# Two mixture-of-experts feed-forwards around a recurrent attention, on one core: the last seven slots of tokens in halves of 128, the routing steps in another order, and 20 extra products in the drain of the attention

## The chip, the core and the metric

The kernel runs on one core of one Trainium2 chip. A core has five engines that run side by side and wait for each other through semaphores: PE (TensorE, matrix products), DVE (VectorE), ACT (ScalarE), POOL (GpSimd) and SP (SyncE, which issues transfers here). The metric is the device time of one execution in microseconds (us), as the median of several runs. The profile is one execution of the same program, taken by the hardware profiler.

## The reference, cut to what matters

Tokens are (8, 512, 256), so 4096 tokens of 256 numbers. The layer is a feed-forward, an attention, and a second feed-forward, each added to its input:

```python
x = x + 0.5 * _L0_ffn_ref(_layernorm(x), ...)
x = x + _L0_attn_ref(_layernorm(x), ...)
x = x + 0.5 * _L0_ffn_ref(_layernorm(x), ...)
```

The feed-forward is one shared expert that sees all tokens, and 8 experts of which each token takes its best 2:

```python
shared_out = jnp.einsum('tsh,shd->td', jax.nn.silu(sg) * su, sw2)
logits = xf @ router_w.T + experts_bias
rw, sel = jax.lax.top_k(logits, K)                      # K = 2 of E = 8
rw = jax.nn.softmax(rw, axis=-1)
cw = (jax.nn.one_hot(sel, E) * rw[..., None]).sum(axis=1)
eo = jax.nn.silu(einsum('td,edh->teh', xf, w1)) * einsum('td,edh->teh', xf, w3)
moe_out = jnp.einsum('te,teh,ehd->td', cw, eo, w2)      # D = 256, H = 512
```

The attention is a recurrence over time: 16 heads of 16 states each, whose 16 by 17 gates per token come out of a softmax, `new = A_t @ state + u_t`. The change touches its last stretch alone.

## The kernel before

**Precision.** Every number enters PE as two float16 parts, high and low, so a product of two matrices is three products of parts (high by high, high by low, low by high).

**Items.** A feed-forward (`ffn`, run twice, as `f1` and `f2`) works in items of ITEM = 256 tokens. There are 16 shared items, which take their tokens in order, and SPARSE = 39 sparse items (slots of 256 places): 2 x 4096 pairs of a token and an expert fill at least 32 slots, and 8 experts can leave up to 7 more partly filled. All 39 are always computed, whatever is in them. `f1` runs `early` = 12 shared items, then the 39 sparse ones, then 4 shared ones; `f2` runs 8, 39 and 8.

**One item on PE** is, in this order: `up` of half 0 of the hidden width (24 products of 128x128 weights with 256 tokens, L546), 8 transposes of the next item's rows (L472), `down` of half 0 of the item before (12 products, L561), `up` of half 1 (24) and `down` of half 1 of the item before (12). In between, for each half: ACT takes silu (L741), DVE multiplies (L972), ACT rounds to the high part (L748), DVE makes the low part (L978). In a sparse item the weights stand at an address that a register holds, which PE loads from `experts_of_tiles` (`load_expert`).

**Sparse rows.** POOL gathers a slot's rows from DRAM with two indirect transfers of 128 rows (L1073), up to GATHER_AHEAD = 5 slots ahead but never before the buffer of the slot two before it is transposed, and scatters its results with two more (L1080). ACT copies the result out of PSUM for that (`y_stage`, L769).

**Routing** runs on DVE inside the first shared items. `best_logits` (L869, L872) and `best_experts` (L877) pick the two experts, `members` (L882 to L887) makes the 0/1 matrix that PE turns into ranks (`ranks`, L509 and L510), `counts`, `slots`, `tiles` and `places` (L901 to L937) give each token its slot, `one_hots` (L945, L947) makes four groups of matrices that PE multiplies (`tokens_of_slots`, L517) to get the list of tokens by slot, and `decode` (L954 to L965) writes that list (`tok_ok`) and the list for the scatter (`pos_ok`). Before, they stand in DVE's code between the halves of items 0 to 6; PE asks for the ranks between items 1 and 2, and for the four groups behind items 5 and 6. Each engine runs its code in the order written; there is no other scheduler.

**Weights.** In `f1` the weights of the 8 experts are scaled and rounded on ACT (L54, L59) and their low parts made on POOL (L65), 24 parts, two in each of the 12 early items; the last six pass through two small buffers that DVE's routing also uses. The first sparse item waits for all of them. POOL stops before part 9 until the routing's last product is done (`inv_ok`).

**The drain of the attention.** Behind its last full iteration the attention still finishes its last tokens (`out_transpose`, `out_product` on PE; `out_columns`, `output` on ACT), while the rows for `f2` are normalised and put through the router: for n = 0 to 15 PE does `products(n)` (L214, 12 products with 8 columns) and `rows_turned(n + 2)` (L204, 8 transposes). `by_act` is 8.

## Time and profile before

| | us |
|---|---|
| median of 3 runs | 1924.82 |
| the 3 runs | 1924.46, 1924.82, 1926.60 |
| the profiled execution, its own time | 1926.45 |
| of it the span from the first to the last instruction | 1924.4 |

The span holds 42825 instructions. `f1` goes from 0 to about 610 us, the attention from there to about 1419, and `f2` from there to the end. In the rows further down, an instruction's row gives its start, its busy time (of all that are merged in the row, `x24` being 24 of them), engine, line, operation and operands as out<-in, and in square brackets how long the engine was idle before it and whose work ended that. The busy time of a run of products is longer than the distance to the next row, since products overlap: rates are read from the starts. A row that begins with a stretch A:B gives its length and then the busy time (and the number of instructions) of PE, PEld (PE's weight loads), DVE, ACT and POOL in this order, then PE's granted clock as a share of full speed, the share of the DMA engines that is busy, and GB/s. The names are those of buffers in the program: `work` holds the rows and hidden values, `gate_weights` and `expert_weights` are reused for much else than their names say.

### The profile page before, as it was taken

Reading aid. Unit: us, or ns where it says so; the run is one execution under the profiler, and the core shown is the slowest. Engines: PE = TensorE matmul, PEld = TensorE weight load, DVE = VectorE, ACT = ScalarE, POOL = GpSimd, SP = SyncE. Lnnn points to the kernel's source line nnn. Section 1 sums busy time; section 2 is a strip of 40 time slices with the busy share of each in tenths; the row PEclk is TensorE's granted clock in tenths of the full one; section 3 lists DMA queues with packets and bytes.
Section 4 is the critical chain, followed back from the end, with each engine's and each line's share of the span. In section 5 each row is a group of like instructions: output and inputs, shape, how many; then the busy total and the mean of one; then the engine's idle time right before and its main releaser. Section 6 shows DMA issues by size and latency. Waiting matters only on the chain. (4 is left out here: it accounts for less than half of the span.)

```text
span 1924.4 us, 42825 instructions
## 1 busy us (share of the span) xinstructions
PE 1625.3 (84%) x14384; PEld 1268.6 (66%) x14385; DVE 1277.3 (66%) x3983; ACT 853.0 (44%) x1592; POOL 907.9 (47%) x1253
## 2 busy tenths in 40 slices
PE   2788799999993788888888888887369899999996
PEld 2576699998972445555555555554258699989995
DVE  6687333333359389999999999999957433333356
ACT  3765444444433434444444444443544344444442
POOL 1325344444412467777777777777300244444410
PEclk9998899999995899999999999999569899999998
DMA  9601222222236388999989999899352121221236
GB/s 181 225 1 36 81 98 93 95 95 88 87 100 196 86 222 228 234 225 228 218 228 232 231 225 225 221 232 230 70 184 102 34 64 62 65 65 62 57 103 178
DMA packets 208505, 273.65 MB, mean 142 GB/s; under 512 B 78896, under 2 KB 185904, under 8 KB 204016
## 3 DMA queue, kind: packets, MB, share of 16 engines
q1 hardware_dynamic: 191744, 226.00, 44.8%
q0 software_dynamic: 16624, 45.91, 7.7%
q8 instruction: 76, 1.25, 0.3%
q14 instruction: 61, 0.50, 0.1%
HBM read 149.70 MB, written 122.16 MB: 141 GB/s over the span
## 5 line engine op out<-in xcount | busy, mean ns | idle before, releaser
L546 PE MATMUL psum<-work,expert_weights 128*128 128x256 f16 x5280 | 629.1, 277 | 21.9 <-POOL expert_weights L65 9.8
L546 PEld LDWEIGHTS psum<-work,expert_weights 128*128 (+1 forms) x5280 | 523.2, 99 | 92.9 <-issue 14.4
L1304 PE MATMUL psum<-gate_weights,work 128*128 128x272 f16 (+1 forms) x3840 | 481.6, 270 | 7.0 <-POOL work L1585 3.7
L972 DVE SCALAR_TENSOR_TENSOR work<-work,psum 128x512 f32<-128x512 f32 x220 | 151.0, 686 | 377.7 <-ACT work L741 377.3
L1304 PEld LDWEIGHTS psum<-gate_weights,work 128*128 128x128 f16 x3840 | 314.7, 98 | 120.7 <-issue 62.8
L1073 POOL DMA_INDIRECT work<-token_rows,tokens_of_slots x156 | 152.8, 979 | 386.0 <-PE psum L472 256.7
L561 PE MATMUL psum<-expert_weights,work 128*128 (+1 forms) x2640 | 325.2, 273 | 2.1 <-DVE work L978 2.1
L741 ACT ACTIVATE work<-psum 128x512 f32<-128x512 f32 x220 | 130.8, 595 | 352.9 <-PE psum L546 352.3
L978 DVE TENSOR_TENSOR work<-work 128x512 f16<-128x512 f32 x220 | 163.8, 744 | 168.8 <-ACT work L748 168.8
L561 PEld LDWEIGHTS psum<-expert_weights,work 128*128 128x128 f16 x2640 | 253.4, 98 | 31.5 <-issue 1.8
L1469 ACT ACTIVATE expert_weights<-psum 128x544 f32<-128x544 f32 x256 | 159.5, 623 | 202.4 <-PE psum L1337 202.4
L1656 DVE TENSOR_REDUCE work<-psum 128x16 bf16<-128x272 f32 x512 | 220.3, 430 | 28.0 <-PE psum L1304 28.0
L1720 DVE TENSOR_REDUCE psum<-expert_weights 128x16 f32<-128x272 f32 x512 | 227.2, 444 | 16.7
L1563 POOL TENSOR_TENSOR work<-expert_weights 128x512 f32<-128x512 f32 x128 | 169.3, 1323 | 101.9 <-ACT expert_weights L1469 101.9
L748 ACT ACTIVATE work<-work 128x512 f16<-128x512 f32 x220 | 138.5, 629 | 170.6 <-DVE work L972 170.5
L1715 DVE TENSOR_TENSOR expert_weights<-expert_weights,psum 128x256 f32<-128x256 f32 x512 | 209.4, 409 | 4.4 <-DMA expert_weights<-gates 4.4
L1080 POOL DMA_INDIRECT expert_outputs<-gate_weights,places_of_slots x156 | 154.8, 992 | 96.2 <-ACT gate_weights L769 51.6
L1566 POOL TENSOR_TENSOR work<-work 128x256 f32<-128x256 f32 (+2 forms) x384 | 183.3, 477 | 30.1
L1474 ACT ACTIVATE work<-psum 32x128 bf16<-32x128 bf16 x256 | 67.6, 264 | 197.8 <-PE psum L1331 197.7
L1331 PE MATMUL psum<-work 128*32 128x128 bf16 x256 | 58.8, 230 | 92.1 <-DVE work L1656 92.1
L1331 PEld LDWEIGHTS psum<-work 128*32 128x32 bf16 x256 | 23.7, 92 | 164.3 <-DVE work L1656 161.6
L1679 DVE RECIPROCAL expert_weights<-expert_weights 128x16 f32<-128x16 f32 x512 | 124.2, 243 | 0.0
(179 smaller groups left out, 1495.6 us busy)
## 6 DMA issues: line engine op xcount, KB each, us to landing
gates<-expert_weights SPq DMA_DIRECT2D x128, 576.0 KB, 6.5
expert_weights<-gates SPq DMA_DIRECT2D x128, 576.0 KB, 7.4
work<-expert_outputs SPq DMA_DIRECT2D x64, 256.0 KB, 3.3
expert_weights<-in_w SPq DMA_DIRECT2D x18, 512.0 KB, 10.5
split_weights<-expert_weights SPq DMA_DIRECT2D x18, 512.0 KB, 2.7
expert_weights<-split_weights SPq DMA_DIRECT2D x1, 9216.0 KB, 36.7
token_rows<-gate_weights SPq DMA_DIRECT2D x2, 4096.0 KB, 14.6
expert_weights<-in_W_a POOLq DMA_DIRECT2D x17, 256.0 KB, 4.5
```

The lines of the kernel that those rows point to most:

```text
L546: last = pe.matmul(ps[:, h, c * ITEM:(c + 1) * ITEM], g.wf[:, bass.ds(wbase + off, P)], xt[par][:, lx, k], start=(i == 0), stop=(i == 5))
L561: last = pe.matmul(yp[:, par, s * D:(s + 1) * D], hb[2 * par + h][:, lh, c, s * P:(s + 1) * P], g.wf[:, bass.ds(wbase + off, D)], start=(h ...
L978: dve.tensor_tensor(hb[2 * par + h][:, 1].rearrange("p c t -> p (c t)"), hid[h], hb[2 * par + h][:, 0].rearrange("p c t -> p (c t)"), ALU. ...
L1073: pool.indirect_dma_start(rows[n % 2][:, s * D:(s + 1) * D], None, g.xn_dram, bass.IndirectOffsetOnAxis(ap=g.tok[:, c:c + 1], axis=0)).the ...
L1080: pool.indirect_dma_start(g.outs, bass.IndirectOffsetOnAxis(ap=g.place[:, c:c + 1], axis=0), yst[n % 2][:, s * D:(s + 1) * D], None).then_ ...
L1304: last = pe.matmul(out, left[:, l, k], right[r][:, k], start=(i == 0), stop=(i == 5))
L1469: act.activation(gate[par][:, 2 * j:2 * j + 2, 0:GATE], lp[r][:, :, 0:GATE], ACT.Exp, scale=1.0 / WS).then_inc(ex_ok, 1)
L1563: pool.tensor_tensor(t4, e[:, :, :, 1:9], e[:, :, :, 9:17], ALU.add).then_inc(tr, 1)
L1566: pool.tensor_tensor(tree[:, :, 0:wd], tree[:, :, 0:wd], tree[:, :, wd:2 * wd], ALU.add).then_inc(tr, 1)
L1656: dve.tensor_reduce(mx[r][:, h % 2 * M:h % 2 * M + M], lp[r][:, h % 2, 0:GATE].rearrange("p (i j) -> p i j", j=M + 1), AX.X, ALU.max).then ...
L1715: dve.tensor_tensor(rows[:, :, 1:], rows[:, :, 1:], prev.unsqueeze(1).broadcast_to((P, M, M)), ALU.mult).then_inc(sc, 1)
L1720: dve.tensor_reduce(dots, rows, AX.X, ALU.add).then_inc(sc, 1)
```

## The change

Three things are changed; what is computed stays the same.

1. **Halves.** The 39 slots become WHOLE = 32 slots of 256 places and HALVES = 7 of 128. Each expert's tokens fill whole slots, and what is left over goes into one more whole slot if it is more than 128 tokens, into a half if it is 128 or fewer. For the seven halves `up`, silu, the multiplication and the two parts run on 128 tokens (`width`), `down` has 6 products instead of 12 in each half of the hidden width, there are 4 transposes instead of 8, and one gather and one scatter instead of two. Places by slot (SLOT_TILES) go from 78 to 71. `counts`, `slots` and `tiles` get ten more small operations on DVE to find the places, counting all.
2. **Orders.** `best_logits`, `best_experts` and `members` stand ahead of item 0 on DVE, and `ranks` between items 0 and 1 on PE; the other routing steps move up so that the last group and `decode` are in item 5 instead of 6, and PE's `tokens_of_slots` behind items 4 and 5. POOL stops before part 7 instead of 9. In the drain the last `out_transpose` and `out_product` go from n = 7 and 8 to n = 9 and 10, ACT's `out_columns` and `output` from n = 7 and 8 to n = 9 and 11.
3. **Products of constants.** `keep_clock` adds 20 products of the identity with the shared weights, 128x128 by 256 columns, into a PSUM bank that nobody reads: three behind each of n = 11 to 14 in the drain and eight behind n = 15.

```diff
-SPARSE = 2 * BATCH * TIME // ITEM + NE - 1
+WHOLE = 2 * BATCH * TIME // ITEM
+HALVES = NE - 1
+SPARSE = WHOLE + HALVES
+RANKS = SPARSE + 1 + HALVES
...
-SLOT_TILES = SPARSE * ITEM // P
+SLOT_TILES = 2 * WHOLE + HALVES
...
+        def transfers(n):
+
+            return 2 * 16 * (min(n, WHOLE + n % 2) // 2) + 16 * (max(n - WHOLE, 0) // 2)
+
+        def columns_of(n):
+
+            return range(2 * n, 2 * n + 2) if n < WHOLE else range(WHOLE + n, WHOLE + n + 1)
...
-                        for s in range(2):
+                        for s in range(tiles):
...
-                                last = pe.matmul(ps[:, h, c * ITEM:(c + 1) * ITEM], g.wf[:, bass.ds(wbase + off, P)],
-                                                 xt[par][:, lx, k], start=(i == 0), stop=(i == 5))
+                                last = pe.matmul(ps[:, h, c * ITEM:c * ITEM + width], g.wf[:, bass.ds(wbase + off, P)],
+                                                 xt[par][:, lx, k, 0:width], start=(i == 0), stop=(i == 5))
...
-                        for s in range(2):
+                        for s in range(width // P):
...
             item(0, 0, ws, None, lambda: shared_rows(1, 1), nothing)
+            ranks()
             item(1, 1, ws, ws, lambda: shared_rows(2, 2), nothing)
-            ranks()
             item(2, 0, ws, ws, lambda: shared_rows(3, 3), nothing)
             for n in range(3, 7):
                 item(n, n % 2, ws, ws, lambda: shared_rows(n + 1, n + 1), lambda: pe.wait_ge(y_sh, n - 2))
-                if n >= 5:
-                    tokens_of_slots(2 * (n - 5))
-                    tokens_of_slots(2 * (n - 5) + 1)
+                if n in (4, 5):
+                    tokens_of_slots(2 * (n - 4))
+                    tokens_of_slots(2 * (n - 4) + 1)
...
+                item(early + m, 1, cur, before, half_of_even, lambda: pe.wait_ge(y_sp, m - 2), P, P)
+                item(early + m + 1, 0, expert(0), cur, half_of_odd, lambda: pe.wait_ge(y_sp, m - 1), P, P)
...
+                then(dve.tensor_scalar(whole_end, ntile, float(ITEM), None, ALU.mult))
+                then(dve.tensor_tensor(odd, count, whole_end, ALU.is_gt))
+                then(dve.tensor_tensor_scan(odd_end, odd, prod[:, 0:NE], 0.0, ALU.add, ALU.add))
+                then(dve.scalar_tensor_tensor(out=move, in0=tend, scalar=2.0, in1=odd_end, op0=ALU.mult, op1=ALU.add))
+                then(dve.tensor_scalar(move, move, -float(P), float(P * SLOT_TILES), ALU.mult, ALU.add))
...
+                then(dve.tensor_tensor(beyond3, slot3, whole_end.unsqueeze(1).broadcast_to((P, TILES, NE)), ALU.is_ge))
+                then(dve.tensor_tensor(beyond3, beyond3, move.unsqueeze(1).broadcast_to((P, TILES, NE)), ALU.mult))
...
+                then(dve.tensor_tensor(slot_of, slot_of, beyond, ALU.add))
...
-            item(0, 0, None, (best_logits, best_experts))
-            item(1, 1, 0, (members, None))
-            item(2, 0, 1, (shares, counts))
-            item(3, 1, 2, (slots, tiles))
+            best_logits()
+            best_experts()
+            members()
+            item(0, 0, None)
+            item(1, 1, 0, (counts, slots))
             places()
-            item(4, 0, 3, (lambda: one_hots(0), lambda: one_hots(1)))
-            item(5, 1, 4, (None, lambda: one_hots(2)))
-            item(6, 0, 5, (lambda: one_hots(3), decode))
+            item(2, 0, 1, (tiles, shares))
+            item(3, 1, 2, (lambda: one_hots(0), lambda: one_hots(1)))
+            item(4, 0, 3, (None, lambda: one_hots(2)))
+            item(5, 1, 4, (lambda: one_hots(3), decode))
+            item(6, 0, 5)
             item(7, 1, 6)
...
-                    if i == 9:
+                    if i == 7:
...
-                if n == by_act - 1:
+                if n == by_act + 1:
                     pe.wait_ge(o_sb, last - LAG_A + 1)
                     out_transpose(last, turned_slot(last - LAG_O))
-                if n == by_act:
+                if n == by_act + 2:
                     pe.wait_ge(ot_full, last - LAG_A + 2)
                     out_product(last + 1, product_slot(last + 1 - LAG_A))
+                if n > by_act + 2:
+                    keep_clock(pe, g, 8 if n == SHARED - 1 else 3)
 
         @block.scalar
         def _(act):
...
-                if n == by_act - 1:
+                if n == by_act + 1:
                     out_columns(k + 1, turned_slot(k + 1))
-                if n == by_act:
+                if n == by_act + 3:
                     output(k + 1, product_slot(k + 1))
 
...
+def keep_clock(pe, g, n):
+
+    for _ in range(n):
+        pe.matmul(g.psum[:, 1, 0:256], g.ident16, g.wf[:, NE * WEXP:NE * WEXP + 256], start=True, stop=True)
```

How the instructions stand, first around the ranks at the start of `f2`, on PE before (L546 `up`, L472 transposes, L561 `down`, L509 and L510 the ranks):

```order
L546 MATMUL psum<-work,expert_weights 128x256 x48
L472 MATMUL psum<-identity,gate_weights 128x128 x8
L561 MATMUL psum<-expert_weights,work 128x256 x12
L546 MATMUL psum<-work,expert_weights 128x256 x24
L561 MATMUL psum<-expert_weights,work 128x256 x12
L509 MATMUL psum<-gate_weights,before 128x256
L510 MATMUL psum<-gate_weights,ones 128x256
L546 MATMUL psum<-work,expert_weights 128x256 x24
```

and on PE now (L496, L575, L590, L533 and L534 are the same in this order):

```order
L496 MATMUL psum<-identity,gate_weights 128x128 x8
L575 MATMUL psum<-work,expert_weights 128x256 x24
L533 MATMUL psum<-gate_weights,before 128x256
L534 MATMUL psum<-gate_weights,ones 128x256
L575 MATMUL psum<-work,expert_weights 128x256 x24
L496 MATMUL psum<-identity,gate_weights 128x128 x8
L590 MATMUL psum<-expert_weights,work 128x256 x12
```

The ranks moved from behind item 1 to ahead of it.

On DVE at the same place before (L972 and L978 belong to the items, the rest to the routing):

```order
L807 UNCONDITIONAL_BRANCH
L972 SCALAR_TENSOR_TENSOR work<-work,psum 128x512
L978 TENSOR_TENSOR work<-work 128x512
L869 SCALAR_TENSOR_TENSOR work<-psum,router_bias 128x256
L872 MAX work<-work 128x8 x32
L972 SCALAR_TENSOR_TENSOR work<-work,psum 128x512
L978 TENSOR_TENSOR work<-work 128x512
L877 MAX_INDEX gate_weights<-work 128x8 x32
L879 TENSOR_TENSOR gate_weights<-work 128x32
```

and now (L1042 and L1049 belong to the items):

```order
L865 UNCONDITIONAL_BRANCH
L927 SCALAR_TENSOR_TENSOR work<-psum,router_bias 128x256
L930 MAX work<-work 128x8 x32
L935 MAX_INDEX gate_weights<-work 128x8 x32
L937 TENSOR_TENSOR work<-work 128x32
L940 CAST gate_weights<-gate_weights 128x64
L943 TENSOR_TENSOR work<-iota,gate_weights 128x256 x2
L945 TENSOR_TENSOR gate_weights<-work 128x256
L1042 SCALAR_TENSOR_TENSOR work<-work,psum 128x512
L1049 TENSOR_TENSOR work<-work 128x512
```

The steps up to `members` moved ahead of the first multiplication of item 0.

The end of the drain on PE before (L204 the transposes, L214 the router's products, L472 and L546 already `f2`):

```order
L204 MATMUL psum<-identity,gate_weights 128x128 x8
L214 MATMUL psum<-router_weights,work 128x8 x12
L204 MATMUL psum<-identity,gate_weights 128x128 x8
L214 MATMUL psum<-router_weights,work 128x8 x24
L1155 UNCONDITIONAL_BRANCH
L465 UNCONDITIONAL_BRANCH
L472 MATMUL psum<-identity,gate_weights 128x128 x8
L546 MATMUL psum<-work,expert_weights 128x256 x24
```

and now (L212, L222, L496 and L575 are the same; L1830 is `keep_clock`):

```order
L212 MATMUL psum<-identity,gate_weights 128x128 x8
L1830 MATMUL psum<-expert_weights,identity 128x256 x3
L222 MATMUL psum<-router_weights,work 128x8 x12
L1830 MATMUL psum<-expert_weights,identity 128x256 x3
L222 MATMUL psum<-router_weights,work 128x8 x12
L1830 MATMUL psum<-expert_weights,identity 128x256 x8
L1229 UNCONDITIONAL_BRANCH
L489 UNCONDITIONAL_BRANCH
L496 MATMUL psum<-identity,gate_weights 128x128 x8
L575 MATMUL psum<-work,expert_weights 128x256 x24
```

Behind each step from n = 11 stand products of constants, and eight of them between the last product of the router and the transposes for item 0 of `f2`.

A half on PE now, from the loop over the halves, the first rows of an `up` (L575) and a whole `down` (L590) (ISA and REGISTER_ALU rows are work on registers, mostly the weights' address; the weight loads, one for each product, are not listed):

```order
L568 ISA
L575 ISA
L575 MATMUL psum<-work,expert_weights 128x128
L575 ISA
L575 MATMUL psum<-work,expert_weights 128x128 x2
L575 ISA
...
L698 REGISTER_ALU
L583 ISA
L590 ISA
L590 MATMUL psum<-expert_weights,work 128x256
L590 ISA
L590 MATMUL psum<-expert_weights,work 128x256 x2
L590 ISA
L590 MATMUL psum<-expert_weights,work 128x256
L590 ISA
L590 MATMUL psum<-expert_weights,work 128x256 x2
```

The products of `up` have 128 columns instead of 256; their number and that of the address computations is that of a whole slot. `down` has 6 instead of 12.

## Rows read from the trace of the kernel before

**Rows 1.** the page, busy time of the engines: time, share, instructions.

```profile
PE 1625.3 (84%) x14384; PEld 1268.6 (66%) x14385; DVE 1277.3 (66%) x3983; ACT 853.0 (44%) x1592; POOL 907.9 (47%) x1253
```

**Rows 2.** one stretch of `f1`'s sparse items, busy time by engine, granted clock, transfers.

```profile
240.00:540.00 300.00, 300.00 (x2895) 270.12 (x2893) 99.40 (x144) 136.16 (x217) 137.15 (x140) 1.00 0.27 90
```

**Rows 3.** timeline of PE in the same stretch, one whole item (columns as told above).

```profile
403.84 2.79 PE L546 MATMUL psum<-work,expert_weights 128*128 128x256 f16 x24
...
406.46 0.61 PE L472 MATMUL psum<-identity,work 128*128 128x128 f16 x8
...
406.91 1.48 PE L561 MATMUL psum<-expert_weights,work 128*128 x12
...
412.15 2.78 PE L546 MATMUL psum<-work,expert_weights 128*128 128x256 f16 x24
```

**Rows 4.** timeline of PE, attention: products of 128 columns and the row behind.

```profile
1011.78 0.84 PE L1304 MATMUL psum<-gate_weights,work 128*128 128x128 f16 x12
...
1012.56 0.40 PE L1337 MATMUL psum<-work 32*128 32x272 bf16 x2
```

**Rows 5.** the page, costliest groups: gathers and scatters of POOL, mean ns of one.

```profile
L1073 POOL DMA_INDIRECT work<-token_rows,tokens_of_slots x156 | 152.8, 979 | 386.0 <-PE psum L472 256.7
...
L1080 POOL DMA_INDIRECT expert_outputs<-gate_weights,places_of_slots x156 | 154.8, 992 | 96.2 <-ACT gate_weights L769 51.6
```

**Rows 6.** timeline of DVE, the routing of `f2`.

```profile
1427.21 0.69 DVE L972 SCALAR_TENSOR_TENSOR work<-work,psum 128x512 f32<-128x512 f32 x1 [10.82 <-ACT work L741]
...
1429.25 0.42 DVE L869 SCALAR_TENSOR_TENSOR work<-psum,router_bias 128x256 f32<-128x256 f32 x1
...
1438.60 0.68 DVE L972 SCALAR_TENSOR_TENSOR work<-work,psum 128x512 f32<-128x512 f32 x1
...
1440.59 0.21 DVE L882 CAST gate_weights<-gate_weights 128x64 f32<-128x64 uint32 x1
...
1442.09 0.68 DVE L972 SCALAR_TENSOR_TENSOR work<-work,psum 128x512 f32<-128x512 f32 x1
...
1448.94 0.69 DVE L972 SCALAR_TENSOR_TENSOR work<-work,psum 128x512 f32<-128x512 f32 x1 [4.17 <-ACT work L741]
...
1497.38 1.45 DVE L947 TENSOR_TENSOR gate_weights<-lanes,gate_weights 128x1248 f16<-128x1248 f16 x1
```

**Rows 7.** timeline of PE, the routing of `f2` and the first sparse item.

```profile
1442.23 0.28 PE L509 MATMUL psum<-gate_weights,before 128*128 128x256 f16 x1 [4.32 <-DVE gate_weights L887]
...
1499.90 5.09 PE L546 MATMUL psum<-work,expert_weights 128*128 128x256 f16 x24
...
1507.23 0.62 PE L472 MATMUL psum<-identity,work 128*128 128x128 f16 x8 [2.24 <-DMA work<-token_rows,tokens_of_slots]
...
1514.59 2.78 PE L546 MATMUL psum<-work,expert_weights 128*128 128x256 f16 x24
```

**Rows 8.** timelines of PE and DVE, the routing of `f1`.

```profile
66.39 0.48 PE L491 MATMUL psum<-router_weights,work 128*128 128x8 f16 x12 [0.82 <-ACT work L683]
...
74.90 0.69 DVE L972 SCALAR_TENSOR_TENSOR work<-work,psum 128x512 f32<-128x512 f32 x1 [10.71 <-ACT work L741]
...
96.75 0.69 DVE L972 SCALAR_TENSOR_TENSOR work<-work,psum 128x512 f32<-128x512 f32 x1 [3.28 <-ACT work L741]
...
152.86 1.45 DVE L947 TENSOR_TENSOR gate_weights<-lanes,gate_weights 128x1248 f16<-128x1248 f16 x1
...
168.01 2.79 PE L546 MATMUL psum<-work,expert_weights 128*128 128x256 f16 x24 [2.02 <-DVE work L972]
...
211.30 4.28 PE L546 MATMUL psum<-work,expert_weights 128*128 128x256 f16 x24 [9.85 <-POOL expert_weights L65]
```

**Rows 9.** the drain of the attention: a stretch, and PE at its end.

```profile
1410.00:1421.50 11.50, 5.50 (x80) 4.91 (x80) 4.35 (x13) 5.56 (x9) 0.00 (x0) 0.50 0.11 35
...
1418.60 0.48 PE L214 MATMUL psum<-router_weights,work 128*128 128x8 f16 x12 [0.81 <-ACT work L229]
...
1421.53 5.01 PE L546 MATMUL psum<-work,expert_weights 128*128 128x256 f16 x24 [1.12 <-ACT work L733]
```

More of the change, by code:

```diff
@@ L466, in _, with transposes @@
         def _(pe):
[L467 removed]
+            def transposes(src, bank, done, tiles=2):
                 for l in range(2):
                     for k in range(KD):
[L471 removed]
+                        for s in range(tiles):
                             last = pe.transpose(bank[:, l, k, s * P:(s + 1) * P], src((s * 2 + l) * D + k * P), g.ident16)
@@ L1018, in _ @@
                 item(b + 1, 0, None)
+            item(early + WHOLE - 1, 1, None)
+            for n in range(WHOLE, SPARSE):
+                item(early + n, n % 2, None, width=P)
             def combine(t):
```

179 lines of the change are left out of this document (109 added, 70 removed).

## The prediction, made before the changed kernel ran

> **What bounds the kernel now.** I read first the page's list of busy times [rows 1]: PE is busy for 84% of the span, far more than any other engine, so PE is the engine to look at; the question is which of its time is full and which is waiting. A stretch of the sparse items says it [rows 2]: in 300 us PE is busy for 300.00 at granted clock 1.00, and DVE, ACT and POOL for 99.40, 136.16 and 137.15. PE alone sets the pace there; whatever is taken from its products comes off the end. The timeline of one whole item [rows 3] gives its price: 412.15 - 403.84 = 8.31 us, of which the 8 transposes take 406.91 - 406.46 = 0.45 and the other 72 products (8.31 - 0.45) / 72 = 0.109 each, 256 columns at full clock with nothing between. 300 / 8.31 is 36.1 items, so an item costs ACT 3.77, DVE 2.75 and POOL 3.80.
>
> The second place is the routing inside the first shared items [rows 6 to 8], where the bound changes: PE waits for DVE, the ranks alone 4.32 us, and starts the item behind the last group of matrices at a halved clock (24 products in 5.09 instead of 2.62). There DVE's code sets the end. The third is the drain of the attention [rows 9], where PE is busy for 5.50 of 11.50 us at granted clock 0.50, in short runs, each waiting for ACT or DVE.
>
> **Part 1, the halves.** A half keeps 48 products of `up` with 128 columns instead of 256, 12 of `down` instead of 24 with 256 columns as before, and 4 transposes instead of 8. What does a product of 128 columns take? The attention has 12 in a row [rows 4]: busy 0.84, of which the last 0.17 overlap what follows (as 2.79 busy against 2.62 to the next start in [rows 3]), so 0.67 / 12 = 0.056 each; to the start of the row behind it is 0.78, 0.065 each. The transposes, also 128 columns with a weight load each, take 0.45 / 8 = 0.056. I take 0.056. A half then costs 48 x 0.056 + 12 x 0.109 + 4 x 0.056 = 2.69 + 1.31 + 0.22 = 4.22, and saves 4.09. There are 7 in each of two feed-forwards: 14 x 4.09 = **57.2 us**.
>
> What could be late instead? Even if nothing became shorter for them, ACT's 3.77 and DVE's 2.75 per item fit into 4.22; they shrink too, since the tiles have half the columns. POOL goes from four indirect transfers to two, some 2.0 us [rows 5]. The steps from silu to the low part follow each other and are asked for one whole item later. So I cost the cover at nothing; if a wait of 0.5 us opened in each half, it would be 7 us in all. The bounds of this term: above, nothing lower than 0.056 is in the trace; below, 0.093 for a product, which is a weight load's mean busy time (270.12 / 2893, [rows 2]), if loads could not run beside the shorter products. Then a half costs 48 x 0.093 + 1.31 + 0.37 = 6.14 and the term is 14 x 2.17 = 30.4. I stay near 0.056, since two separate rows show it for just such pairs.
>
> Beside this row stands a rule that speaks against it. The Trainium skill, "TensorE: Matmul & The Clock Gate", section "Back-to-back issue gap", says that in a real stream of weight loads and products with 128 columns a product takes about 81 ns, and that the shorter figure is that of a product alone. The trace disagrees for 12 in a row [rows 4]; a run of 24 it does not show. By the page's figure the term would be some 40 us (an estimate); it is the first rival below.
>
> **Part 2, the routing in `f2`.** Before, DVE begins its part with the first multiplication at 1427.21, after 10.82 us of idleness, and ends the fourth group at 1497.38 + 1.45 = 1498.83 [rows 6]: 71.6 us. Now `best_logits` to `members` use that idle time. They cost 1442.09 - 1429.25 = 12.84, less two multiplications with their low parts that stand among them (one is 1440.59 - 1438.60 = 1.99): 8.9. They can start when the router's last product is done, before at 1418.60 + 0.48 = 1419.1 [rows 9], now about 1.0 later (part 4), at 1420.1, and end at 1429.0, some 1.8 after item 0's first multiplication started before; PE's start is later as well, so nearly nothing is lost there. The length now: 71.6, less item 6's own work, which no longer stands ahead of the last group (2 x 1.99 and an addition of 0.6: 4.6), less the idle time of 4.17 that late ranks caused [rows 6], plus 2.4 for the ten new operations (seven or so at 0.2, three on 256 elements at 0.4 as L869, less a tenth of the four L947, whose places go from 78 to 71), plus 1.0 because the steps now meet ACT's waits elsewhere: 66.2. DVE is through at 1486.3 instead of 1498.8. Then PE: before it took 1499.90 - 1498.83 = 1.07 to the next item and was at the first sparse `up` at 1514.59 [rows 7], with one item, a cold start and a wait of 2.24 for gathered rows between. Now two items lie between: 1486.3 + 1.1 + 2 x 8.31 + 2.5 for the cold start = 1506.5, and the gather, issued an item earlier, is hidden. Gain **8.0 us**; between 4 (steps that stretch) and 11.
>
> **The routing in `f1`** is the same with POOL's work beside it [rows 8]. Before: 74.90 to 152.86 + 1.45 = 154.31, 79.4 us. Now from 66.39 + 0.48 = 66.9, and 79.4 - 4.6 - 3.28 + 2.4 = 73.9 later, so 140.8. Before, the next `up` but one item began at 168.01, 13.7 after; now one item more lies between: 140.8 + 13.7 + 8.3 = 162.8, a gain of 5.2. PE's wait of 9.85 for the last weights at 211.30 stays: ACT makes the last six parts in items 9 to 11, so that chain moves with the items and not against them. That POOL stops at part 7 takes two of its pieces out of DVE's way and hands them to a time when POOL is idle; nothing. Gain **5.0 us**, between 1 and 8.
>
> **Part 3, the moved steps of the drain.** They decide in which step ACT waits. But the last tiles' statistics need the last `output`, which is now three steps later, and the last rows need these. A step is 20 products; 80 in 11.50 us are four [rows 9], 2.9 a step. I take 0, within 3 either way.
>
> **Part 4, the 20 products of constants.** Twelve stand ahead of the router's last product, eight behind it and ahead of item 0. In the drain's clock a product of 256 columns takes 5.01 / 24 = 0.209 [rows 9], 12 of them 2.5; most falls into time in which PE waits for ACT anyway (0.81 before the last product alone). I take 1.0 for what delays DVE's start; it is in part 2. The eight delay item 0 by up to 1.7. What they can bring is item 0's first `up` at full clock, 2.4 less. Both hardly count, for DVE's 8.9 us of routing end where item 0's silu is ready, early or late.
>
> **The sum.** 57.2 + 8.0 + 5.0 = 70.2. Against the profiled execution's own time, 1926.45 - 70.2 = 1856.3; that execution was 1.6 above the median of the runs (1924.82), so the median comes to 1854.6, **1855 us**.
>
> **The rivals.**
>
> A. *Products of 128 columns in a long stream do not reach 0.056.* For it: rows 4 show 12 in a row and an `up` has 24, with a computed address before two of three products. Against: the transposes' 0.056 in the same stream. Price: 0.079, the middle of 0.065 and 0.093; a half saves 48 x 0.030 + 1.31 + 0.13 = 2.9, in all 40.6: 1924.8 - 40.6 - 13.0 = 1871. Chance 0.15.
>
> B. *The routing gives nothing*, because what it gives DVE is eaten by its new steps and by waits for ACT, and `f1` waits for its weights anyway. For it: the 9.85. Against: DVE's idle 10.8 and 10.7 are really there. 1924.8 - 57.2 = 1867.6. Chance 0.11.
>
> C. *A product costs 0.109 whatever its columns.* Then the halves do not do what they say; they save only 12 products and 4 transposes, 1.5 each, 21.5 in all: 1924.8 - 21.5 - 13.0 = 1890. Against it stand rows 3 and 4. Chance 0.03.
>
> D. *Slower: PE runs out of instructions.* A half has 128 loads and products and some 47 works on registers, 175 instructions in code that is new and run once or twice, where the whole slots run in a loop. Whole items prove a supply of one in 40 ns (210 in 8.31). The change loses from 9.24 us for a half on (8.31 and a fourteenth of 13.0), one in 53 ns; at 60 ns a half takes 10.5, 14 x 2.2 - 13.0 = +17.7: 1942. Against: the attention is straight code too and got 24 in 0.78. Chance 0.03.
>
> **How the numbers follow.** The forecast has 0.68, with a range of its own from 1847 (both routings near their upper ends and a drain that gains a little: 78 us in all) to 1863 (both near their lower ends: 62). B and A lie at 1868 and 1871; taking them in, the range is 1847 to 1874, which leaves out C, D and the far side of A. A measurement of this kernel can tell 0.2%, some 4 us. All cases but D are faster by far more: faster 0.96, same 0.01, slower 0.03.
>
> **What would show it.** In the profile after: 24 products of 128 columns of `up` in 1.34 us and a half item in 4.2; ranks of `f2` with no wait before them, DVE's routing starting straight behind the router's last product, at about 1386 on a time scale that is 34 us earlier by then (28.6 of halves and 5 of routing), and the first sparse `up` of `f2` at about 1472; the products of constants inside PE's idle time. The prediction is wrong if a half takes more than 5 us, if PE shows new idle time before `down` in the halves, or if the last group of matrices in `f2` ends less than 60 or more than 72 us after the router's last product.

## The result and the profile after

| | median, us | runs | ratio to before, 95% interval | profiled run, us | its span, us | clock |
|---|---|---|---|---|---|---|
| before | 1925.39 | 1924.46 to 1926.6 | 1 | 1926.45 | 1924.4 | 0.947 |
| after | 1876.65 | 1874.83 to 1878.21 | 0.9746 [0.9729, 0.9763] | 1875.15 | 1873.3 | 0.952 |

The change makes the kernel 2.5% faster, some 49 us. The prediction was 1855 with a range up to 1874: the sign was right, but a third of the gain is missing, and the time lies above the range. The page's list of busy times, against [rows 1]:

```profile
PE 1581.1 (84%) x14180; PEld 1225.6 (65%) x14181; DVE 1268.6 (68%) x4003; ACT 834.4 (45%) x1592; POOL 881.0 (47%) x1227
```

PE has 44.2 us less of busy time, and 51.1 us of the span are gone. The timeline of PE in the halves of `f1` says what is missing. Columns as before: start, busy, engine, line, operation, and in brackets the idle time ahead and what ended it.

```profile
473.98 1.50 PE L575 MATMUL psum<-work,expert_weights 128*128 128x128 f16 x24
475.32 0.39 PE L496 MATMUL psum<-identity,work 128*128 128x128 f16 x4
...
481.83 0.84 PE L590 MATMUL psum<-expert_weights,work 128*128 x6 [0.42 <-issue]
482.51 2.09 PE L575 MATMUL psum<-work,expert_weights 128*128 128x128 f16 x24
...
487.43 0.38 PE L496 MATMUL psum<-identity,work 128*128 128x128 f16 x4
488.67 0.92 PE L590 MATMUL psum<-expert_weights,work 128*128 x6 [0.85 <-issue]
...
502.45 0.84 PE L590 MATMUL psum<-expert_weights,work 128*128 x6 [1.01 <-issue]
...
514.27 0.61 PE L496 MATMUL psum<-identity,gate_weights 128*128 128x128 f16 x8
...
517.69 2.56 PE L575 MATMUL psum<-work,expert_weights 128*128 128x256 f16 x22
```

And the waits in this stretch (what waited for what: us in all, times, longest), PE's two:

```profile
PE psum L590 <- issue: 2.9, 5, 1.0
...
PE psum L575 <- DVE work L1042: 0.4, 1, 0.4
```

The first `up`s do what was forecast: 24 products of 128 columns from 473.98 to the transposes at 475.32, in 1.34. From 482.51 on an `up` is busy for 2.0 to 2.3, but for the last one at 515.37 with 1.80, and idle time called issue, five times and 2.9 us in all, stands before the `down` behind the transposes. The four halves between the transposes at 487.43, in the third half, and at 514.27, in the seventh, take 6.71 each on the mean; the same four in `f2` take 6.44. The seven slots take 517.69 - 473.98 = 43.71. The prediction had 4.22 for a half.

The routing is the other part. DVE and PE in `f2`, against [rows 6, 7]:

```profile
1397.52 0.42 DVE L927 SCALAR_TENSOR_TENSOR work<-psum,router_bias 128x256 f32<-128x256 f32 x1 [3.88 <-PEq L1229]
...
1461.42 1.33 DVE L1017 TENSOR_TENSOR gate_weights<-lanes,gate_weights 128x1136 f16<-128x1136 f16 x1
```

```profile
1395.88 0.46 PE L222 MATMUL psum<-router_weights,work 128*128 128x8 f16 x12 [0.16 <-ACT work L237]
...
1399.24 2.79 PE L575 MATMUL psum<-work,expert_weights 128*128 128x256 f16 x24 [1.12 <-ACT work L786]
...
1406.54 0.28 PE L533 MATMUL psum<-gate_weights,before 128*128 128x256 f16 x1 [1.44 <-DVE gate_weights L945]
...
1462.81 1.14 PE L541 MATMUL psum<-gate_weights,work 128*128 128x71 f16 x16 [6.14 <-DVE gate_weights L1017]
1463.76 3.92 PE L575 MATMUL psum<-work,expert_weights 128*128 128x256 f16 x24
...
1475.82 0.61 PE L496 MATMUL psum<-identity,work 128*128 128x128 f16 x8
...
1481.51 2.78 PE L575 MATMUL psum<-work,expert_weights 128*128 128x256 f16 x24
```

And `f1`, against [rows 8]:

```profile
139.82 1.33 DVE L1017 TENSOR_TENSOR gate_weights<-lanes,gate_weights 128x1136 f16<-128x1136 f16 x1
```

```profile
64.77 0.48 PE L515 MATMUL psum<-router_weights,work 128*128 128x8 f16 x12 [0.81 <-ACT work L735]
...
206.88 4.29 PE L575 MATMUL psum<-work,expert_weights 128*128 128x256 f16 x24 [8.27 <-issue]
```

One more pair of rows is needed to split the gain: PE's first row behind the wait between `f1` and the attention, before and after.

```profile
634.51 0.66 PE L1297 MATMUL psum<-identity,work 128*128 128x128 f32 x2 [26.76 <-ACT work L1449]
```

```profile
613.59 0.66 PE L1371 MATMUL psum<-identity,work 128*128 128x128 f32 x2 [26.75 <-ACT work L1525]
```

With these rows the 51.1 us of the span fall into five stretches:

| stretch | before | after | gain | forecast |
|---|---|---|---|---|
| start to the first sparse `up` of `f1` | 211.30 | 206.88 | 4.4 | 5.0 |
| from there to the attention | 423.2 | 406.7 | 16.5 | 28.6 |
| attention, to the router's last product | 784.1 | 782.3 | 1.8 | 0 |
| from there to the first sparse `up` of `f2` | 96.0 | 85.6 | 10.4 | 8.0 |
| from there to the end | 409.8 | 391.8 | 18.0 | 28.6 |

The halves bring 34.5 instead of 57.2. The 1.8 of the attention is chance as far as the runs show: the kernels below have this stretch at 782.9 to 784.4, with the new places of its last steps and with the old ones, and before stands within that range. Each of these numbers is one profiled run.

### The profile page after: what moved, and what is told of

It is laid out like the page before. It is cut to its first block and busy times, and to the rows that moved or that the text cites. A ratio compares the mean times of both kernels' runs of the same rounds, so it can differ in the third digit from the quotient of the medians.

```text
span 1873.3 us, 42273 instructions
## 1 busy us (share of the span) xinstructions
PE 1581.1 (84%) x14180; PEld 1225.6 (65%) x14181; DVE 1268.6 (68%) x4003; ACT 834.4 (45%) x1592; POOL 881.0 (47%) x1227
## 3 DMA queue, kind: packets, MB, share of 16 engines
q8 instruction: 81, 1.33, 0.3%
## 5 line engine op out<-in xcount | busy, mean ns | idle before, releaser
L575 PE MATMUL psum<-work,expert_weights 128*128 128x256 f16 (+1 forms) x5280 | 601.8, 269 | 28.1 <-DVE work L1042 17.2
L575 PEld LDWEIGHTS psum<-work,expert_weights 128*128 (+1 forms) x5280 | 500.6, 99 | 98.4 <-issue 21.9
L1042 DVE SCALAR_TENSOR_TENSOR work<-work,psum 128x512 f32<-128x512 f32 (+1 forms) x220 | 143.5, 652 | 342.4 <-ACT work L797 342.1
L1148 POOL DMA_INDIRECT work<-token_rows,tokens_of_slots x142 | 139.5, 983 | 370.8 <-PE psum L496 270.0
L590 PE MATMUL psum<-expert_weights,work 128*128 (+1 forms) x2472 | 306.5, 273 | 6.4 <-issue 4.8
L797 ACT ACTIVATE work<-psum 128x512 f32<-128x512 f32 (+1 forms) x220 | 124.9, 568 | 336.0 <-PE psum L575 335.6
L1049 DVE TENSOR_TENSOR work<-work 128x512 f16<-128x512 f32 (+1 forms) x220 | 158.5, 721 | 159.1 <-ACT work L804 159.1
L590 PEld LDWEIGHTS psum<-expert_weights,work 128*128 128x128 f16 x2472 | 235.4, 98 | 36.1 <-issue 7.7
L804 ACT ACTIVATE work<-work 128x512 f16<-128x512 f32 (+1 forms) x220 | 132.4, 602 | 162.1 <-DVE work L1042 162.0
L1154 POOL DMA_INDIRECT expert_outputs<-gate_weights,places_of_slots x142 | 140.8, 991 | 90.1 <-ACT gate_weights L826 49.8
```

The lines of the kernel that those rows point to most:

```text
L575: last = pe.matmul(ps[:, h, c * ITEM:c * ITEM + width], g.wf[:, bass.ds(wbase + off, P)], xt[par][:, lx, k, 0:width], start=(i == 0), stop ...
L590: last = pe.matmul(yp[:, par, s * D:(s + 1) * D], hb[2 * par + h][:, lh, c, s * P:(s + 1) * P], g.wf[:, bass.ds(wbase + off, D)], start=(h ...
L804: act.activation(chunks(hb[2 * par + h][:, 0].rearrange("p c t -> p (c t)"), width), chunks(hid[h], width), ACT.Copy).then_inc(h_hi, 1)
L1042: dve.scalar_tensor_tensor(out=chunks(hid[h], width), in0=chunks(hid[h], width), scalar=AS / WS, in1=chunks(up_[:, h], width), op0=ALU.mul ...
L1049: dve.tensor_tensor(low, chunks(hid[h], width), high, ALU.subtract).then_inc(h_lo, 1)
```

## The experiments

**Two theories.** T1: PE's sequencer sets the pace in the halves. By this is meant whatever works through PE's instructions in their order, the work on registers included, ahead of the products themselves. Before two of three products of `up`, and four of six of `down`, it computes the weights' address from the expert's number; with 256 columns it has time for that, with 128 not. T2, rival A of the prediction: the stream of weight loads and products of 128 columns is itself no faster than some 0.085.

**e1: constant addresses in the halves.**

```diff
-            before, cur = cur, expert(0)
+            before, cur = cur, 0
...
-                before, cur = expert(0), expert(1)
+                before, cur = 0, 0
...
-                    load_expert(m + 1, 0)
```

> The changed kernel, with the weights of the 14 half items read at a constant address (always expert 0's) and without the load of the expert's number in them; so the halves' part of the result is that of another expert, while products, shapes, waits and transfers are the same. In the changed kernel the first seven halves take 6.24 us each where 4.22 was predicted, an `up` 2.0 to 2.3 instead of 1.34, and PE shows 0.2 to 1.0 of idle time put down to issue before a `down`. Theory T1 (PE's instruction supply): per half some 40 computations of an address, the multiplication of the number and the load go, about 47 of 175 instructions; each `up` should take 1.34 to 1.5, the idle time put down to issue should vanish, a half should take 4.2 to 4.7, and the time should fall by 14 x 1.6 to 14 x 2.0, to some 1848 to 1854 us. Rival T2 (weight load and product of 128 columns simply cost 0.085 in a long stream, as rival A of the prediction has it): an `up` stays at 2.0 to 2.3 and the time at 1876.

Measured: 1855.79 us, 0.9631 [0.9615, 0.9647]. The timeline of PE:

```profile
476.16 1.50 PE L575 MATMUL psum<-work,expert_weights 128*128 128x128 f16 x24
...
483.90 1.50 PE L575 MATMUL psum<-work,expert_weights 128*128 128x128 f16 x24
485.24 0.82 PE L590 MATMUL psum<-expert_weights,work 128*128 128x256 f16 x6
...
488.12 1.50 PE L575 MATMUL psum<-work,expert_weights 128*128 128x128 f16 x24
...
504.09 0.61 PE L496 MATMUL psum<-identity,gate_weights 128*128 128x128 f16 x8
...
507.19 2.78 PE L575 MATMUL psum<-work,expert_weights 128*128 128x256 f16 x24
```

Every `up` takes 1.34 (483.90 to 485.24) and a half, from there to 488.12, 4.22; no idle time is left, and the seven slots take 507.19 - 476.16 = 31.03. Same products, same columns, same weight loads: T2 falls. The Trainium skill, "TensorE: Matmul & The Clock Gate", section "Back-to-back issue gap", has 81 ns for a product with 128 columns in a real stream; all 14 `up`s of these halves contradict it, with 1.34 / 24 = 0.056. That the changed kernel's `up`s come near 81 ns has another cause.

**e2: only `up` at a constant address.**

```diff
             def up(gi, par, h, wbase, width):
+                if width == P:
+                    wbase = 0
```

> The changed kernel, with only `up` of the halves at a constant address (expert 0's), `down` and the load of the expert's number as they are; the halves' part of the result is wrong by that. It takes 32 of the 40 address computations of a half away and leaves 8 and the load. T1: if all instructions of PE cost the same 36 ns (6.24 / 175), a half needs 143 of them, 5.1 us, and the time falls by some 15 us to 1861; if the computations cost more than a product's own entries, `up` takes 1.34 and the half is near 4.5, the time near 1852, unless the load holds it back. T2: no change, 1876.

Measured: 1853.13 us, 0.9624 [0.9605, 0.9643]. The halves are those of e1, 4.22 each, although the 8 computations of the `down`s and the load of the number are there. So not all instructions cost alike: at one price for all, 143 of them would have taken 5.1 us. And the load costs nothing by itself when the sequencer has time. The transposes in the third and the seventh half:

```profile
483.52 0.39 PE L496 MATMUL psum<-identity,work 128*128 128x128 f16 x4
...
500.38 0.61 PE L496 MATMUL psum<-identity,gate_weights 128*128 128x128 f16 x8
```

Four halves are 500.38 - 483.52 = 16.86, so 4.22 each on the mean.

**e3: registers, but no load.**

```diff
             def half_ahead(n):
                 half_rows(n)
-                load_expert(n, n % 2)
...
-                    load_expert(m + 1, 0)
...
-                    load_expert(m + 2, 1)
```

> The changed kernel, without the 14 loads of the expert's number in the halves: they go on with the numbers that the last whole slots had, still as registers with an address computation before two of three products; the halves' part of the result is wrong by that. It separates the load from the computations. If the load makes the idle time before `down` (0.42 to 1.01 behind the transposes), that idle time goes, each `up` stays at 2.0 to 2.3, and the half falls from 6.24 to 5.5 to 5.8: the time to 1866 to 1870. If that idle time is only the supply of instructions running empty over the four short transposes, it shrinks by one instruction's time and the time stays within 2 of 1876. T2 expects no change either, so this run says nothing on it.

Measured: 1871.4 us, 0.9719 [0.9699, 0.9738]. From the profile, with the transposes in the third and in the seventh half:

```profile
489.42 0.38 PE L496 MATMUL psum<-identity,work 128*128 128x128 f16 x4
...
490.41 2.09 PE L575 MATMUL psum<-work,expert_weights 128*128 128x128 f16 x24
...
513.38 0.61 PE L496 MATMUL psum<-identity,gate_weights 128*128 128x128 f16 x8
```

The idle time called issue is gone, the `up`s are still 2.0 to 2.3 busy. The four halves take (513.38 - 489.42) / 4 = 5.99, against 6.71 with the load. Where the sequencer is the bound, the load costs 0.7 us a half here. In `f2` the same four halves take 5.98 without it and 6.44 with it, so its price is 0.5 to 0.7.

**e8 and e9: fewer computations.** How much is one worth? e8 reads the first of the two matrices of `up` at a constant address, e9 only its first row block; both are without the load, as e3.

```diff
+                                base = 0 if width == P and o in (O1H, O1L) else wbase
-                                last = pe.matmul(ps[:, h, c * ITEM:c * ITEM + width], g.wf[:, bass.ds(wbase + off, P)],
+                                last = pe.matmul(ps[:, h, c * ITEM:c * ITEM + width], g.wf[:, bass.ds(base + off, P)],
```

In e9 the condition has `and k == 0` too.

> The changed kernel without the loads of the expert's number in the halves, and with the weights of the first matrix of `up` at a constant address (expert 0's), those of the second by register: 16 computations of an address are left in the two `up`s of a half, beside the 8 of its `down`s; the halves' part of the result is wrong by that. Measured so far: with 32 in the `up`s and no load a half takes 5.7 to 6.0 us, with none 4.22. If every one of PE's instructions costs the sequencer the same, 5.8 / 172 = 34 ns, 16 fewer give 5.8 - 0.54 = 5.3 for a half. If a computation costs more than a product's own entries, as 4.22 for the 140 instructions with constant `up` would have it (at most 30 ns each, so at least 45 ns for a computation), a half takes 5.0 or less. First half item to first shared item: 36 to 37 or 34 to 35 us, against 40.1 with all 32 and 31.0 with none.

> As the run before, but only the first row block of the first matrix is read at a constant address (expert 0's): 24 computations are left in the two `up`s of a half and 8 in its `down`s; no load of the number; the halves' part of the result is wrong by that. Measured so far: 40 computations 5.8 us for a half, 24 of them 4.22, PE's own pace. If a computation costs c and everything else of a half r, r + 40c = 5.8 and r + 24c is at most 4.22, so c is at least 0.099 and r at most 1.85. Then 32 computations give 5.05 for c = 0.10 and 4.7 for c = 0.14; about 36 or 34 us from the first half to the first shared item. A price of 34 ns for each instruction alike, which the last run already speaks against, would give 5.5.

Measured: e8 1854.28 us, 0.9628 [0.9601, 0.9656]; e9 1860.87 us, 0.9670 [0.9641, 0.9699]. PE in e8, then in e9, with the transposes in the third and the seventh half:

```profile
485.58 0.39 PE L496 MATMUL psum<-identity,work 128*128 128x128 f16 x4
...
502.47 0.61 PE L496 MATMUL psum<-identity,gate_weights 128*128 128x128 f16 x8
```

```profile
488.34 0.38 PE L496 MATMUL psum<-identity,work 128*128 128x128 f16 x4
...
496.96 1.79 PE L576 MATMUL psum<-work,expert_weights 128*128 128x128 f16 x24
...
508.24 0.61 PE L496 MATMUL psum<-identity,gate_weights 128*128 128x128 f16 x8
```

| computations in a half | 40 and the load | 40 (e3) | 32 (e9) | 24 (e8) | 8 and the load (e2) | 0 (e1) |
|---|---|---|---|---|---|---|
| us for a half, mean of four | 6.71 | 5.99 | 4.98 | 4.22 | 4.22 | 4.22 |

(The first, second and third mean hold one wait for DVE, of 0.41, 0.33 and 0.25, so at most 0.1 a half.) From e3 to e9 eight computations are worth 5.99 - 4.98 = 1.01, that is 0.127 each; in `f2`, with 5.98 and 4.99, 0.123. All the rest of a half costs the sequencer then 5.99 - 40 x 0.127 = 0.9 us, and e8 would need 0.9 + 24 x 0.127 = 3.9, under PE's own 4.22, as it shows. So a price of 34 ns for every instruction is refuted; a computed address costs 0.127, and by this line all 64 products and transposes with their weight loads 0.9 together. The line rests on two points, so the 0.9 is an estimate. The third point bounds it: in e8 all but the 24 computations can take 4.22 - 24 x 0.127 = 1.2 at most, if the times add up. Whether the computation itself takes this time, or the product that must wait for its result, these runs don't tell. Up to some 26 computations in 4.22 us are free.

**e5: a version without the bound.** DVE copies the next half's `up` weights to a fixed place, so that PE needs no computation for them in six of the seven halves. Nothing is left out.

```diff
+            def stage_weights(n, h, reg):
+                wbase = dve.snap(reg, min_val=0, max_val=NE - 1) * WEXP
+                src = g.wf[:, bass.ds(wbase, 4 * PART)].rearrange("p (j s c t) -> p j s c t", s=2, c=2, t=P)[:, :, h]
+                dve.tensor_copy(stage[h], src).then_inc(st_ok, 1)
...
+                wt = stage[h][:, off // HID, c] if from_stage else g.wf[:, bass.ds(wbase + off, P)]
```

Part 0 lies in columns 3072 to 4096 of `work`, part 1 in the halves of `hb` that the half items leave empty. DVE copies part h for the next slot as soon as PE is through `up` h of this one.

> A complete kernel: the changed one, in which DVE copies the `up` weights of the next half's expert to a fixed place (2 copies of 2048 columns of 16 bits per half, into parts of the work buffer that the halves leave empty), for the last six of the seven halves; PE's `up` then reads a constant address, and only `down` and the load of the number keep registers. DVE works 1.7 us in a half (four steps of 0.42), so it has 2.5 us for two copies. If T1 holds and a copy takes 0.6 to 1.2 us: a half takes 4.22, as in the run with `up` at a constant address, first half item to first shared item about 31 us instead of 43.7, and the time is 1852 to 1856, the best so far with nothing left out. If a copy goes at 1.17 ns per column (1.33 us for the 1136 columns of the comparison L1017), it takes 2.4 us, DVE needs 6.5 us per half, PE waits for it, and the time is 1876 to 1880. The 1.1 us or so that the copies delay silu's partner on DVE should cost nothing, since what they feed is asked for an item later.

Measured: 1853.25 us, 0.9628 [0.9612, 0.9644]. The best complete kernel, 23 us faster than the change. PE and DVE in one half:

```profile
485.46 1.50 PE L582 MATMUL psum<-work 128*128 128x128 f16 x24
486.80 0.82 PE L597 MATMUL psum<-expert_weights,work 128*128 x6
...
489.68 1.50 PE L582 MATMUL psum<-work 128*128 128x128 f16 x24
```

```profile
484.91 0.69 DVE L1068 COPY work<-expert_weights 128x2048 f16 x1
485.52 0.41 DVE L1049 SCALAR_TENSOR_TENSOR work<-work,psum 128x256 f32<-128x256 f32 x1
...
487.13 0.69 DVE L1068 COPY work<-expert_weights 128x2048 f16 x1 [0.29 <-PE psum L582]
```

And a stretch of 21.25 us in the halves of e5 (busy time and number of PE, weight loads, DVE, ACT, POOL; granted clock; transfers), below it one of 26.80 in those of the changed kernel:

```profile
481.25:502.50 21.25, 21.25 (x326) 20.58 (x325) 14.43 (x31) 11.90 (x31) 10.52 (x10) 1.00 0.30 106
```

```profile
482.50:509.30 26.80, 23.79 (x258) 18.26 (x257) 6.67 (x16) 9.19 (x24) 7.98 (x9) 1.00 0.24 84
```

PE is full, at a half in 4.22, and DVE goes from 25% busy to 68%. A copy of 2048 columns takes 0.69, 0.61 to the next start, and PE waits for none. The cheap end of the expectation was right; the dear one, 2.4 us, had been taken from a comparison (L1017), which takes 3.5 times as long for a column (1.33 / 1136 against 0.69 / 2048). The Trainium skill, "VectorE: DVE Perf Modes", section "The TRN2 errata — SBUF-src ops pay a fixed extra latency per instruction", gives 693 ns for a copy of 2048 bf16 columns; the trace agrees, with 0.69 for float16.

**e6: the orders without the halves.** The kernel before, with all the rest of the change.

```diff
-            item(0, 0, None, (best_logits, best_experts))
-            item(1, 1, 0, (members, None))
+            best_logits()
+            best_experts()
+            members()
+            item(0, 0, None)
...
```

> The kernel before with everything of the change but the halves: the new orders of the routing on PE, DVE and POOL, the moved steps of the drain and the 20 products of constants; 39 whole slots as before. It separates the routing's gain from that of the halves. The prediction had 13.0 for the routing. The trace of the changed kernel was read as 4.4 in `f1`, 10.4 in `f2` and 2.6 in between, in all some 17; the halves bring five to ten more operations of DVE, some 2.4 us in each routing, which are left out here. So 17 to 20 less than before, 1906 to 1908, if that reading is right, with the halves worth 30 to 32; if the routing's gain is really near 13 or below, 1912 or more, and the halves would be worth 35.

Measured: 1909.33 us, 0.9913 [0.9896, 0.9929]: 15.7 less than before, by the interval between 13.7 and 20.0, so it falls between the two expectations. The prediction's 13.0 and twice 2.4 for the operations that e6 doesn't have, 17.8, lie in the interval. PE's router product and first sparse `up` in `f1`:

```profile
65.93 0.48 PE L491 MATMUL psum<-router_weights,work 128*128 128x8 f16 x12 [0.81 <-ACT work L683]
...
205.19 5.30 PE L546 MATMUL psum<-work,expert_weights 128*128 128x256 f16 x24 [9.21 <-issue]
```

From one to the other it takes 139.3, the changed kernel 206.88 - 64.77 = 142.1: the new operations for the halves cost 2.9 in `f1`, where 2.4 was forecast. (Part of it comes back: the first sparse `up` is busy for 5.30 in e6 and for 4.29 in the changed kernel, and e6 takes 425.6 from there to the attention, 2.4 more than before. What the rest of that is stays open.) The step to halves, these operations included, is then worth 1909.33 - 1876.65 = 32.7 as the change has it, and 1909.33 - 1853.25 = 56.1 with e5. In e5's trace the two stretches from the first sparse `up` on, the second and the fifth of the table above, are 28.9 and 29.7 shorter than before, 58.6. The prediction's term, 57.2, is what halves are worth when PE can run at its own pace.

**e4 and e7: the drain.** e4 takes the 20 products of constants away, e7 also puts the moved steps back.

```diff
-                if n > by_act + 2:
-                    keep_clock(pe, g, 8 if n == SHARED - 1 else 3)
```

> The changed kernel without the 20 products of constants in the drain of the attention. In the changed kernel the clock rose at about 1394, before item 0 of the second feed-forward, whose first `up` takes 2.79 where before it took 5.01; and DVE's routing waits until PE has left the block, with the last 8 of these products in it. If these products are what raised the clock: item 0's first `up` is back near 5, the end 1 to 2.5 us later (the drain is shorter by up to 1.0): 1877 to 1879. If the moved steps of the drain did it, or if the routing on DVE ends item 0 anyway: within 0.5 of 1876.65, or a little faster, as DVE could start some 1 us sooner.

> The changed kernel with the two steps of the drain back in their old places and without the 20 products of constants. The run without the products alone was at 1877.32 against 1876.65, no difference. If the moved steps are worth what the trace's 2.6 us between the two feed-forwards suggest, 1878 to 1880; if they are worth nothing, as the prediction had it, 1876 to 1877. In both cases item 0's first `up` is at the halved clock, near 5 us.

Measured: e4 1877.32 us, 0.9747 [0.9731, 0.9763]; e7 1878.86 us, 0.9755 [0.9736, 0.9775]. The intervals of both overlap with that of the changed kernel. The router's last product, item 0's first `up` and the first sparse `up`, in e4 and in e7:

```profile
1398.37 0.48 PE L222 MATMUL psum<-router_weights,work 128*128 128x8 f16 x12 [0.81 <-ACT work L237]
...
1401.31 4.37 PE L575 MATMUL psum<-work,expert_weights 128*128 128x256 f16 x24 [1.12 <-ACT work L786]
...
1483.99 2.78 PE L575 MATMUL psum<-work,expert_weights 128*128 128x256 f16 x24
```

```profile
1397.61 0.48 PE L222 MATMUL psum<-router_weights,work 128*128 128x8 f16 x12 [0.82 <-ACT work L237]
...
1400.54 5.30 PE L575 MATMUL psum<-work,expert_weights 128*128 128x256 f16 x24 [1.12 <-ACT work L786]
...
1484.62 2.78 PE L575 MATMUL psum<-work,expert_weights 128*128 128x256 f16 x24
```

Stretches in item 0's first `up`, changed kernel and e4, with the granted clock as the third number from the end:

```profile
1399.30:1402.00 2.70, 2.70 (x27) 2.42 (x28) 2.67 (x41) 1.19 (x1) 0.00 (x0) 1.00 1.04 347
```

```profile
1401.40:1404.00 2.60, 2.60 (x13) 1.85 (x14) 2.57 (x39) 1.15 (x1) 0.00 (x0) 0.50 1.05 349
```

The constants do raise the granted clock ahead of item 0, from 0.50 to 1.00 (1.2 to 2.4 GHz): its first `up` is busy for 2.79 with them, 4.37 and 5.30 without. But from the router's last product to the first sparse `up` e4 takes 85.6, as with them. DVE's routing sets the end of this stretch (PE waits for its last group, 6.14 in the changed kernel), not item 0's first `up`. Two smaller differences cancel in these two profiled runs: in e4 the last group starts 66.1 behind the router's last product and not 66.9, and the `up` behind it is busy for 4.74 and not 3.92. e7 takes 87.0. That is 1.4 more in one profiled run of each: 0.9 until the last group and 0.5 in the `up` behind it (5.26); whether the moved steps bring it stays open.

## Why the prediction was wrong, step by step

**The half's price, the step that failed.** "I stay near 0.056, since two separate rows show it for just such pairs." Both rows, the attention's 12 products and the transposes [rows 3, 4], have addresses that are known when the program is built; none of them has a computation between. The price of PE's own work was right to the hundredth: 4.22 in e1, e2, e5 and e8. What was not priced was the sequencer: 0.9 + 40 x 0.127, about 6.0, and the load's 0.5 to 0.7. Whole items hide this in their 8.31 us. In a half the same work is still there, in full, and 4.22 to hide it. The term came to 34.5 instead of 57.2, near its lower bound of 30.4, but not for the reason of that bound: e1 has the same weight loads, and they ran beside the products.

The evidence was in the text twice. Rival A names "a computed address before two of three products" as a point for it, yet takes its price from products, 0.079. Its time, 1871, was the nearest of all, and its mechanism is refuted by e1. Rival D has the right mechanism, PE out of instructions, but as a case in which the change loses, with break-even at 9.24 for a half; the halves took 6.2 on the mean (43.71 / 7). That the code is new and run once or twice, D's other reason, is not the cause: e1, e2 and e8 have the same loop over the halves and run at 4.22. D's sentence "Whole items prove a supply of one in 40 ns" counts all kinds alike; halving an item takes away products, the cheap kind, and leaves the 40 dear ones. A middle case, D's mechanism at a price at which the change still gains, was missing, and with it a range beyond 1874.

**The first halves.** The first two `up`s of 128 columns ran at 1.34 in the changed kernel too, with all their computations ahead of them. That fits a sequencer that is some instructions in front of PE when the last whole slot ends and has used this up after some 5.5 to 8 us (the third `up`, at 479.50, takes 1.53; the first idle time ends at 481.83). It was not tested by a run of its own. A short stream such as the 12 products of [rows 4] is a poor witness for a long one for this reason as well.

**The cover on other engines.** "I cost the cover at nothing": right. In e1 and e5 PE has no idle time in the halves from the second on; in the changed kernel it waits for DVE once in the halves of each feed-forward, 0.4 us.

**The routing of `f2`.** Forecast: DVE starts 1.5 behind the start of the router's last product, measured 1397.52 - 1395.88 = 1.6; length 66.2, measured 1462.75 - 1397.52 = 65.2, the last group ending 66.4 behind the end of the router's last product; the ranks with no wait before them, measured 1.44 for 4.32; the wait for gathered rows gone, and it is. Gain forecast 8.0, measured 10.4: the rest is the item behind the last group, whose first `up` is at 3.92 instead of 5.09 [rows 7], so that its cold start costs 1.3 and not 2.5, and the 1.0 of length. The former is in part luck: in the other kernels with the new orders that `up` is busy for 3.62 to 5.26.

**The routing of `f1`.** Forecast gain 5.0, measured 4.4; but 1.6 of it is there before the routing begins (64.77 for 66.39), for which no run shows a cause (64.3 to 65.9 in the kernels of the experiments), so the orders bring 2.8, and 5.6 without the halves' operations (e6). The last group ends at 139.82 + 1.33 = 141.15, where 140.8 was forecast, though the start was 1.6 earlier. PE's wait for the last weights is 8.27 instead of 9.85 and stays, as said.

**The drain and the constants.** Moved steps 0 within 3; the attention's stretches and e4 fit, e7 leaves 1.4 open. The constants "hardly count": e4 shows nothing, although they do raise the clock, also as said.

**The tests that the prediction named.** A half over 5 us: it took 6.2. New idle time before `down` in the halves: there, five times in each feed-forward, up to 1.01. The last group of `f2` less than 60 or more than 72 us behind the router's last product: 66.4, right. The two that failed pointed to the right place.

## What to carry to other kernels

When instructions get shorter, count what the engine's sequencer must do between them, and count the kinds apart: an address from a register cost 0.127 us on PE, and all 64 products and transposes of a half together no more than some 1.2 us of the sequencer's time, if the times add up. A full engine hides this until its instructions are halved. Where the address must follow data, an idle engine can copy the data to a fixed place: two copies of 0.69 us on DVE took 32 computations off PE in a half, and twelve such halves gave back 23 us.

## What the runs showed of the hardware

- An address computed from a register on PE: 0.12 to 0.13 us, the wait of its product for it included, and up to about 26 of them hide under 4.22 us of products (e3, e8, e9).
- A load of an expert's number into a register, issued half an item ahead: 0.5 to 0.7 us where the sequencer is the bound (after against e3), nothing where it isn't (e2).
- 24 products of 128 columns with a weight load each: 1.34, 0.056 each, in all 14 `up`s of seven halves (e1).
- A copy of 2048 columns of 16 bits between places of the buffer on DVE: 0.69 us, while the comparison of 1136 such columns takes 1.33.
- The granted clock of PE rose within the drain when 20 products of constants filled its waits: a first `up` of 2.79 instead of 4.37 (e4), worth nothing here.
